# Second layer: the four input rows shared by consecutive blocks are copied on chip by VectorE

## The chip, the core and the metric

The kernel runs on one core of one Trainium2 chip. The time is the device time of one launch in microseconds; it took 5670.4 us in the median of 3 runs (5669.43 to 5674.16). The profiled execution took 5670.9 us, of which the profile's span is 5669.2.

## What is computed

Two layers of "group norm, convolution, add to the input" on x of shape (8, 32, 512, 512), fp32. The second layer, which the change touches, is

```python
# x: the result of layer 1
v = _gn(x)                                            # 16 groups
feat = jnp.einsum('bihw,oi->bohw', v, conv_w) + conv_b[None, :, None, None]
filt = jnp.einsum('kh,bchw,lw->bckl', Ph, feat, Pw)   # 5 x 5 bins of feat
# depthwise 5x5 convolution of feat with its own pooled filter, padding 2
out = conv_general_dilated(feat, filt, groups=B * C)
x = x + out
```

The first layer is a quantised 3x3 convolution with the same frame; it and the group statistics end at about 2400 us and are left as they are.

## The kernel before

**Blocks.** `depthwise` goes through the eight images one after the other, in pairs (p the pair, e the image within it). Images are numbered 0 to 7 here. An image is cut into 9 blocks (N = BLOCKS) of ROWS_OUT = 57 output rows; block i needs ROWS_IN = 61 input rows, r0 = 57 i - 2 on. So the last four rows of a block are the first four of the next. Block 0 has no rows above (two rows are zeroed), block 8 loads 58 and zeroes three. The rows lie in `c_x` (`xt`), which has two slots, [128 partitions, slot, 61 rows, 128 columns] in fp32: 32 channels times 4 quarters of a row's width. A block is loaded by `load_block` (L864) with four DMA issues, one for each quarter (L869), on SyncE's queue, and its semaphore `c_x1_loaded` counts all four.

**Steps.** Each block has 8 steps s. In step s of group j the engines do the pointwise part of block j and the banded (depthwise) part of block j - 1:

- ScalarE: `high` (L1052) turns a part of 16 columns of `c_x` into fp16 (`c_z`), three steps ahead; it evacuates the pointwise product to `feat` (L1065) and half of the banded product to `c_xr` (L1074).
- VectorE: `low` (L1087) makes the rest of that part's fp16 split, two steps ahead; the low half of `feat` (L1114); the other half of `c_xr` (L1121).
- TensorE: 24 matmuls of the pointwise part (L1139 to L1141), then 36 of the banded part (L1160), for which the filter table `c_tt` is the weights. Two banded tiles (`c_tps`) alternate.
- GpSimd: two DMA issues a step that add `c_xr` to the output in memory (L1011).
- SyncE: `load_x1` (L962) loads block j + 2 in group j. It waits until `zl_done` shows that all eight "low" parts of the block in that slot are done, and then issues the four DMAs.

The order on each engine is that of the program; a wait at the head of an engine's queue stands ahead of all that follows. ScalarE in step s issues: feat, `high` for the part three steps ahead, the c_xr evacuation, and in group N (the last banded block of an image, where block 0 of the next image is the pointwise one) after steps 1, 3, 5 and 7 a quarter of the next image's filter table (`load_table`, L958 and L959, on ScalarE's DMA queue).

**The lines around the change.** The part for block j + 1 is `high(j + 1, 0)` in step 5 of group j and `low(j + 1, 0)` in step 6. SyncE's load and its wait:

```python
            if (e, j) not in ((0, 0), (0, 1)):
                eng.wait_ge(zl_done, count(p, e, STEPS * N, STEPS * (j - 1)) + START)
            de, i = own(j)
            load_block(eng, buffers, x_slot(e, j), x1v[e + de::2][p, :, :, :, :], i)
```

The first two blocks of image 0 are loaded earlier, in the stage that makes the statistics (`statistics_of_x1`), by the same `load_block`. The pair loop is a hardware loop over p for the first three pairs; the last pair is written out behind it.

Of the kernel before, what the change touches and what calls it, by code (L numbers as in the profile page):

```python
# [32 lines left out]
ROWS_IN, ROWS_OUT = 61, 57  # L33
# [6 lines left out]
STEPS = 8  # L40
# [161 lines left out]
START = 1  # L202
# [656 lines left out]
def rows_in(i):  # L859

    return (2 if i == 0 else 0), min(ROWS_IN, H + 2 - ROWS_OUT * i)


def load_block(eng, buffers, slot, x1, i):  # L864

    lo, hi = rows_in(i)
    r0 = ROWS_OUT * i - 2
    for q in range(Q):
        eng.dma_start(buffers.xt[C * q:C * q + C, slot, lo:hi, :], x1[q, :, r0 + lo:r0 + hi, :]).then_inc(buffers.x1_loaded[slot], 16)  # L869


def depthwise(nc, nb, k, rstd, buffers, table_d, bias_d, out):
# [6 lines left out]
    with ExitStack() as ctx:  # L879
# [3 lines left out]
        sem = Counted(nc, ctx)  # L883
        xt, z, feat = buffers.xt, buffers.z, buffers.feat
# [8 lines left out]
        t_loaded = [sem(f"c_t_loaded{i}") for i in range(4)]  # L893

        zero_rows = sem("c_zero_rows")
        zh_done, zl_done = sem("c_zh_done"), sem("c_zl_done")
        conv_done, fh_done, fl_done = sem("c_conv_done"), sem("c_fh_done"), sem("c_fl_done")
        band_done, even_out, odd_out = sem("c_band_done"), sem("c_even_out"), sem("c_odd_out")
# [1 line left out]
        begun = sem("c_begun")  # L900
        N = BLOCKS
        TILES = N * STEPS
        assert TILES % XR_SLOTS == 0
        last_rows = H - ROWS_OUT * (N - 1)

# [8 lines left out]
        x1v = out.rearrange("b c h (q w) -> b q c h w", q=Q)  # L914
# [6 lines left out]
        def count(p, e, each, n):  # L921

            return p * (2 * each) + (e * each + n)

        def own(j):
            return j // N, j % N

        def another(p, e):

            return not (isinstance(p, int) and p == PAIRS - 1 and e == 1)  # L930
# [13 lines left out]
        def x_slot(e, j):  # L944
            return (e * N + j) % 2

        def loads_of(p, e, j):

            return p * (N * Q * 16) + ((e * N + j) // 2 + 1) * (Q * 16)
# [12 lines left out]
        def load_x1(eng, p, e, j):  # L962

            if (e, j) not in ((0, 0), (0, 1)):
                eng.wait_ge(zl_done, count(p, e, STEPS * N, STEPS * (j - 1)) + START)
            de, i = own(j)
            load_block(eng, buffers, x_slot(e, j), x1v[e + de::2][p, :, :, :, :], i)

        block = ctx.enter_context(nc.Block())

# [1 line left out]
        def _(sp):  # L972

            def load_last_edge(p, e):

                sp.dma_start(tt[EDGE:EDGE + 1, :, :, :, :].rearrange("k o t w m -> k o (t w m)"),
                             bias_d[2:3, e::2, :, :][:, p, :, :]).then_inc(edge_loaded, 16)

            def group(p, e, j, pointwise, banded):
# [3 lines left out]
                for s in range(STEPS):  # L983
# [3 lines left out]
                    if banded and j == 3 and s == 2:  # L987

                        sp.wait_ge(band_done, count(p, e, TILES, STEPS) + START)
                        load_last_edge(p, e)  # L990
# [5 lines left out]
        def _(pool):  # L996
            pool.wait_ge(begun, START)

            def group(p, e, j, pointwise, banded):
# [5 lines left out]
                for s in range(STEPS):  # L1005
                    m = STEPS * (j - 1) + s
                    n, r0 = rows_out(j - 1), ROWS_OUT * (j - 1)
                    pool.wait_ge(odd_out, count(p, e, TILES, m + 1) + START)
                    pool.wait_ge(even_out, count(p, e, TILES, m + 1) + START)
                    for lo, hi in ((0, SPLIT), (SPLIT, n)):  # L1010
# [4 lines left out]
            for m in range(XR_SLOTS):  # L1015
                pool.wait_ge(stored[m], nb * (TILES // XR_SLOTS) * 32 + 16)

# [22 lines left out]
        def wait_slot(eng, p, e, m):  # L1040
            eng.wait_ge(stored[m % XR_SLOTS], count(p, e, TILES // XR_SLOTS * 32, m // XR_SLOTS * 32) + 16)

        @block.scalar
        def _(act):
            def high(p, e, j, part):
                act.wait_ge(x1_loaded[x_slot(e, j)], loads_of(p, e, j))
                if j in (0, N - 1, N) and part == 0:
                    act.wait_ge(zero_rows, count(p, e, 2, 2 if j == N - 1 else 3 if j == N else 1) + START)

                if (e, j) != (0, 0) or part >= Z_SLOTS:  # L1050
                    act.wait_ge(conv_done, count(p, e, TILES, STEPS * j + part - Z_SLOTS + 1) + START)
                act.activation(split_part(0, j, part), positions(e, j, part), ACT.Identity, scale=scale_of(e, j)).then_inc(zh_done, 1)  # L1052

            def group(p, e, j, pointwise, banded):
                if not banded:
                    for part in range(Z_SLOTS):
                        high(p, e, 0, part)
                elif pointwise:

                    act.wait_ge(band_done, count(p, e, TILES, STEPS * (j - 1)) + START)  # L1060
                for s in range(STEPS):
                    if pointwise:
                        act.wait_ge(conv_done, count(p, e, TILES, STEPS * j + s + 1) + START)
                        dst = feat[0:MAIN, (e * N + j) % 2, 0, :, 1:FP - 1].rearrange("p o (q j) -> p o q j", q=Q)[:, :, :, 8 * s:8 * s + 8]
                        act.activation(dst, cps[0:MAIN, s % 2, :, :].rearrange("p j (q o) -> p o q j", q=Q), ACT.Identity).then_inc(fh_done, 1)  # L1065
                        nxt = ahead(p, e, j, s + 3)
                        if nxt is not None:
                            high(p, e, *nxt)
                    if banded:
                        m = STEPS * (j - 1) + s  # L1070
                        wait_slot(act, p, e, m)
                        act.wait_ge(band_done, count(p, e, TILES, m + 1) + START)
                        res, conv = half_out(m, rows_out(j - 1), 1)
                        act.activation(res, conv, ACT.Identity, scale=1.0 / FS).then_inc(odd_out, 1)  # L1074
                        if pointwise and j == N and s % 2:

                            load_table(act, p, e + 1, s // 2)

            act.wait_ge(begun, START)
            run(act, group)  # L1080

        @block.vector
        def _(dve):
            def low(p, e, j, part):

                dve.wait_ge(zh_done, count(p, e, STEPS * N, STEPS * j + part + 1) + START)
                dve.scalar_tensor_tensor(split_part(1, j, part), positions(e, j, part), scale_of(e, j), split_part(0, j, part),  # L1087
                                         ALU.mult, ALU.subtract).then_inc(zl_done, 1)

            def group(p, e, j, pointwise, banded):  # L1090
                if not banded:

                    dve.tensor_copy(rs[:, 0:1], rstd[:, 0:1])
                    dve.memset(xt[:, 0, 0:2, :], 0.0).then_inc(zero_rows, 1)
                    low(p, e, 0, 0)
                    low(p, e, 0, 1)
                for s in range(STEPS):
                    if pointwise and s == 3 and j == N - 2:

                        dve.wait_ge(zl_done, count(p, e, STEPS * N, STEPS * (N - 2)) + START)  # L1100
                        dve.memset(xt[:, x_slot(e, N - 1), rows_in(N - 1)[1]:, :], 0.0).then_inc(zero_rows, 1)
                    if pointwise and s == 3 and j == N - 1 and another(p, e):

                        dve.wait_ge(zl_done, count(p, e, STEPS * N, STEPS * (N - 1)) + START)
                        dve.memset(xt[:, x_slot(e, N), 0:2, :], 0.0)
                        dve.tensor_copy(scale_of(e, N), rstd[:, e + 1::2][:, bass.ds(p, 1)]).then_inc(zero_rows, 1)
                    if pointwise:
                        nxt = ahead(p, e, j, s + 2)
                        if nxt is not None:
                            low(p, e, *nxt)  # L1110
                        dve.wait_ge(fh_done, count(p, e, TILES, STEPS * j + s + 1) + START)
                        hi, lo = (feat[0:MAIN, (e * N + j) % 2, t, :, 1:FP - 1].rearrange("p o (q j) -> p o q j", q=Q)[:, :, :, 8 * s:8 * s + 8]
                                  for t in range(2))
                        dve.tensor_tensor(lo, cps[0:MAIN, s % 2, :, :].rearrange("p j (q o) -> p o q j", q=Q), hi,  # L1114
                                          ALU.subtract).then_inc(fl_done, 1)
                    if banded:
                        m = STEPS * (j - 1) + s
                        wait_slot(dve, p, e, m)
                        dve.wait_ge(band_done, count(p, e, TILES, m + 1) + START)
                        res, conv = half_out(m, rows_out(j - 1), 0)  # L1120
                        dve.tensor_scalar(res, conv, 1.0 / FS, None, ALU.mult).then_inc(even_out, 1)  # L1121

            dve.wait_ge(begun, START)
            run(dve, group)

        @block.tensor
# [112 lines left out]
```

## Time and profile before

| | before |
|---|---|
| median of 3 runs | 5670.4 us |
| profiled execution | 5670.9 us |
| its span | 5669.2 us |
| first layer and statistics | to about 2405 us |
| second layer | about 2405 to 5669 us |
| TensorE, VectorE, ScalarE, GpSimd busy | 90%, 81%, 71%, 20% |

The page gives busy time, slices of the span and the costliest groups. Other views answer questions on it: the busy time of each engine in chosen stretches, who waited for whom, the instructions in order of time, and the DMA queues in a stretch. Queue q1 is SyncE's (here the block loads), q10 ScalarE's (here the filter tables), q0 GpSimd's (here the stores). A queue's share is the time that its packets took, over 16 engines' time in the stretch; packets overlap, so shares can add up to more than 100%.

### The profile page before, as it was taken

What the parts mean: (1) busy time and instruction counts of PE and PEld (TensorE: products, weight loads), DVE (VectorE), ACT (ScalarE), POOL (GpSimd) and SP (SyncE); (2) the same over time, 40 slices, a digit from 0 to 9 for tenths busy, and PEclk for the clock granted to TensorE, in tenths of its full rate; (3) what the DMA queues carried; (4) which work ended last, traced back from release to release, by engine and by line L of the source; (5) the groups of instructions that cost most, each with busy time, mean ns of one, the idle gap of its engine ahead of it and who ended that gap; (6) DMA issues with size and microseconds to landing.
All of it is one profiled execution on the core that took longest, in us unless ns stands there. A gap on an engine that the chain in (4) does not pass through costs nothing.

```text
span 5669.2 us, 109907 instructions
## 1 busy us (share of the span) xinstructions
PE 5107.7 (90%) x43664; PEld 3715.5 (66%) x43848; DVE 4593.1 (81%) x5377; ACT 4025.6 (71%) x2541; POOL 1154.5 (20%) x1311
## 2 busy tenths in 40 slices
PE   1989898989898989199999899899899899899899
PEld 0434343434343434089889799889799799799798
DVE  6989898989898976588778688778688688688786
ACT  1767676767676767088778688778688688688786
POOL 0000000000000000123333233333233233233233
PEclk9999999999999999599999999999999999999999
DMA  7979797979797964499999999999999999999997
GB/s 284 372 291 395 279 406 282 405 280 398 287 383 302 371 236 201 119 190 182 189 191 188 190 181 177 197 181 186 183 189 183 199 178 180 194 187 186 199 182 120
DMA packets 829155, 1349.81 MB, mean 238 GB/s; under 512 B 60474, under 2 KB 618810, under 8 KB 751418
## 3 DMA queue, kind: packets, MB, share of 16 engines
q0 software_dynamic: 184704, 537.09, 40.7%
q1 hardware_dynamic: 618882, 617.89, 38.6%
q10 hardware_dynamic: 25024, 187.38, 10.1%
q8 instruction: 365, 5.98, 0.4%
q14 instruction: 180, 1.47, 0.1%
HBM read 803.24 MB, written 538.84 MB: 237 GB/s over the span
## 4 chain that ended last, share of the span: by engine, by line
PE 47%; DMA 5%; SPq 3%; DVE 1%; issue 1%; ACT 1%; ACTq 0%; POOL 0%; DVEq 0%; POOLq 0%
PE c_tps L1160 35%; DMA c_x<-out_dram 5%; PE c_cps L1139 4%; PE c_cps L1140 4%; PE c_cps L1141 4%; SPq L869 3%; DVE c_z L1087 1%; DVE c_feat L1114 0%; ACT c_z L1052 0%; ACT c_feat L1065 0%; ACT c_xr L1074 0%; ACTq L958 0%; DVE c_xr L1121 0%; POOL out_dram L1011 0%; ACTq L959 0%
## 5 line engine op out<-in xcount | busy, mean ns | idle before, releaser
L1160 PE MATMUL c_tps<-c_feat,c_tt 123*128 123x256 f16 (+1 forms) x20736 | 2402.9, 274 | 125.7 <-ACT c_xr L1074 116.7
L1160 PEld LDWEIGHTS c_tps<-c_feat,c_tt 123*128 123x128 f16 (+1 forms) x20736 | 2006.5, 98 | 395.3 <-issue 128.2
L508 PE MATMUL b_ps<-b_xq,w0main 128*128 128x512 bf16 x8984 | 1991.7, 381 | 160.0 <-ACT b_haloq L442 150.1
L508 PEld LDWEIGHTS b_ps<-b_xq,w0main 128*128 128x128 bf16 x9168 | 891.5, 97 | 1255.2 <-ACT b_haloq L442 131.1
L1011 POOL DMA_DIRECT2D out_dram<-c_xr x1152 | 1060.8, 1071 | 2272.1 <-DVE c_xr L1121 1755.0
L1052 ACT ACTIVATE c_z<-c_x,c_rs 128x976 f16<-128x976 f32 x576 | 1150.7, 1998 | 254.5 <-DMA c_x<-out_dram 170.1
L1087 DVE SCALAR_TENSOR_TENSOR c_z<-c_x,c_rs,c_z 128x976 f16<-128x976 f32 x576 | 1106.6, 1921 | 138.1 <-ACT c_z L1052 118.2
L1121 DVE TENSOR_SCALAR c_xr<-c_tps 57x1024 f32<-57x1024 f32 (+1 forms) x576 | 701.2, 1217 | 518.2 <-PE c_tps L1160 452.0
L450 ACT ACTIVATE b_q<-b_ps,q_bias 128x1024 int8<-128x1024 f32 x512 | 567.2, 1110 | 599.2 <-PE b_ps L508 554.1
L1074 ACT ACTIVATE c_xr<-c_tps 57x1024 f32<-57x1024 f32 (+1 forms) x576 | 638.5, 1109 | 424.7 <-PE c_tps L1160 399.2
L1065 ACT ACTIVATE c_feat<-c_cps 122x1024 f16<-122x1024 f32 x576 | 822.6, 1428 | 131.5 <-PE c_cps L1141 99.6
L1139 PE MATMUL c_cps<-w_high,c_z 128*128 128x128 f16 x4608 | 808.1, 220 | 70.8 <-DVE c_z L1087 43.5
L1114 DVE TENSOR_TENSOR c_feat<-c_cps,c_feat 122x1024 f16<-122x1024 f32 x576 | 810.4, 1407 | 39.8 <-ACT c_feat L1065 38.3
L1141 PE MATMUL c_cps<-w_high,c_z 128*128 128x128 f16 x4608 | 806.2, 220 | 0.0
L1140 PE MATMUL c_cps<-w_low,c_z 128*128 128x128 f16 x4608 | 805.8, 220 | 0.0
L576 DVE SCALAR_TENSOR_TENSOR b_x<-b_q,b_x 128x2048 f32<-128x2048 int8 x256 | 581.8, 2284 | 205.3 <-ACT b_q L450 205.2
L587 DVE BATCH_NORM_STATS2 b_stats<-b_x 128x6 f32<-128x408 f32 (+5 forms) x1520 | 645.4, 501 | 3.9
L630 POOL DMA_DIRECT2D out_dram<-b_x x128 | 68.2, 533 | 2208.9 <-DVE b_cols L591 2195.7
L424 ACT ACTIVATE b_x<-b_x,b_affine 128x4096 int8<-128x4096 f32 x128 | 485.3, 3792 | 42.3 <-DVE b_affine L543 40.6
L1139 PEld LDWEIGHTS c_cps<-w_high,c_z 128*128 128x128 f16 x4608 | 451.8, 98 | 79.1 <-DVE c_z L1087 43.6
L431 ACT ACTIVATE b_xq<-b_x 128x4096 bf16<-128x4096 int8 x128 | 462.2, 3611 | 1.1
L1140 PEld LDWEIGHTS c_cps<-w_low,c_z 128*128 128x128 f16 x4608 | 453.2, 98 | 6.4
(140 smaller groups left out, 1399.5 us busy)
## 6 DMA issues: line engine op xcount, KB each, us to landing
out_dram<-b_x POOLq DMA_DIRECT2D x128, 2048.0 KB, 8.1
out_dram<-c_xr POOLq DMA_DIRECT2D x576, 384.0 KB, 7.7
c_x<-out_dram SPq DMA_DIRECT2D x224, 976.0 KB, 21.4
b_stream<-in_x_dram SPq DMA_DIRECT2D x168, 1024.0 KB, 9.8
b_x<-in_x_dram ACTq DMA_DIRECT2D x138, 1024.0 KB, 9.1
b_x<-in_x_dram SPq DMA_DIRECT2D x138, 1024.0 KB, 8.8
out_dram<-c_xr POOLq DMA_DIRECT2D x512, 72.0 KB, 9.0
c_tt<-table_scratch ACTq DMA_DIRECT2D x56, 576.0 KB
```

The source lines that it names most:

```text
L508: last = pe.matmul(ps[:, g % 3, j, :], k.w0main[:, y, d, :, :].rearrange("p o r -> p (o r)"), row(2 * i + j + y - 1)[:, d:d + W], start=(y ...
L587: dve.bn_stats(st[:, i * NG + g, :], xt[:, s, a:z, lo:hi])
L1011: pool.dma_start(out[e::2][p, 4 * s:4 * s + 4, r0 + lo:r0 + hi, :].rearrange("c h w -> h c w"), xr_rows(m, lo, hi), accum_op=ALU.add).then ...
L1052: act.activation(split_part(0, j, part), positions(e, j, part), ACT.Identity, scale=scale_of(e, j)).then_inc(zh_done, 1)
L1065: act.activation(dst, cps[0:MAIN, s % 2, :, :].rearrange("p j (q o) -> p o q j", q=Q), ACT.Identity).then_inc(fh_done, 1)
L1087: dve.scalar_tensor_tensor(split_part(1, j, part), positions(e, j, part), scale_of(e, j), split_part(0, j, part), ALU.mult, ALU.subtract). ...
L1114: dve.tensor_tensor(lo, cps[0:MAIN, s % 2, :, :].rearrange("p j (q o) -> p o q j", q=Q), hi, ALU.subtract).then_inc(fl_done, 1)
L1121: dve.tensor_scalar(res, conv, 1.0 / FS, None, ALU.mult).then_inc(even_out, 1)
L1139: pe.matmul(dst, zh, wh, start=True, stop=False)
L1140: pe.matmul(dst, zh, wl, start=False, stop=False)
L1141: last = pe.matmul(dst, zl, wh, start=False, stop=True)
L1160: last = pe.matmul(tps[:, s % 2, o % 4, :], tt[0:rows, o, tp, 2 * d:2 * d + 2, :].rearrange("k w m -> k (w m)"), feat[0:rows, (e * N + i) ...
```

## The change

`load_block` gets a number of rows to skip; a block that is not an image's first leaves out its first four (HALO = 61 - 57). In step 6 of group j VectorE copies rows 57 to 60 of the other slot (block j + 1) over rows 0 to 3 of the slot of block j, for block j + 2. Ahead of it VectorE waits for `zl_done` of block j's last part; behind it a new semaphore `copied` goes up, for which ScalarE waits ahead of a block's first `high` part. No copy is made for an image's block 0. The two blocks that are loaded ahead of the layer still bring all their rows.

```diff
-def load_block(eng, buffers, slot, x1, i):
+def load_block(eng, buffers, slot, x1, i, skip=0):
     lo, hi = rows_in(i)
+    lo = max(lo, skip)
     r0 = ROWS_OUT * i - 2
...
+        copied = sem("c_copied")
...
+        HALO = ROWS_IN - ROWS_OUT
...
-            load_block(eng, buffers, x_slot(e, j), x1v[e + de::2][p, :, :, :, :], i)
+            load_block(eng, buffers, x_slot(e, j), x1v[e + de::2][p, :, :, :, :], i, skip=HALO if i else 0)
+
+        def copies(j):
+
+            return j if j < N else j - 1
...
                 act.wait_ge(x1_loaded[x_slot(e, j)], loads_of(p, e, j))
+                if part == 0 and j % N:
+
+                    act.wait_ge(copied, count(p, e, N - 1, copies(j)) + START)
...
                     low(p, e, 0, 1)
+                    dve.sem_inc(copied, 1)
...
                         if nxt is not None:
                             low(p, e, *nxt)
+                        if s == 6 and (j + 2 < N or another(p, e)) and j + 2 != N:
+
+                            dve.wait_ge(zl_done, count(p, e, STEPS * N, STEPS * (j + 1)) + START)
+                            dve.tensor_copy(xt[:, x_slot(e, j), 0:HALO, :], xt[:, x_slot(e, j + 1), ROWS_OUT:ROWS_IN, :]).then_inc(copied, 1)
                         dve.wait_ge(fh_done, count(p, e, TILES, STEPS * j + s + 1) + START)
```

## Rows read from the trace of the kernel before

**Rows 1.** The page: busy us (share) xinstructions; DMA issues with KB, us to landing.

```profile
PE 5107.7 (90%) x43664; PEld 3715.5 (66%) x43848; DVE 4593.1 (81%) x5377; ACT 4025.6 (71%) x2541; POOL 1154.5 (20%) x1311
...
c_x<-out_dram SPq DMA_DIRECT2D x224, 976.0 KB, 21.4
```

**Rows 2.** Stretches: us, busy (instructions) of PE, PEld, DVE, ACT, POOL; PEclk, DMA, GB/s.

```profile
2764.40:3169.60 405.20, 385.22 (x4322) 350.07 (x4321) 319.39 (x220) 315.98 (x218) 132.58 (x145) 0.98 1.00 188
3169.60:3580.70 411.10, 387.16 (x4322) 351.56 (x4321) 319.79 (x220) 315.68 (x218) 132.54 (x145) 0.97 0.98 185
...
3733.30:3987.20 253.90, 253.90 (x2882) 232.15 (x2881) 213.22 (x148) 210.61 (x145) 88.41 (x97) 1.00 0.98 183
...
3630.00:3640.00 10.00, 2.29 (x33) 2.02 (x31) 1.22 (x1) 0.00 (x0) 0.00 (x0) 0.72 1.12 218
```

**Rows 3.** Waits from 2480 us on: us in total, times, longest.

```profile
ACT c_z L1052 <- DMA c_x<-out_dram: 166.4, 12, 17.9
PE c_tps L1160 <- ACT c_xr L1074: 116.7, 17, 12.5
```

**Rows 4.** ScalarE in time, image 3; then its c_x wait around image 2's start.

```profile
3641.33 1.93 ACT L1052 ACTIVATE c_z<-c_x,c_rs 128x976 f16<-128x976 f32 x1 [17.91 <-DMA c_x<-out_dram]
...
3694.33 1.93 ACT L1052 ACTIVATE c_z<-c_x,c_rs 128x976 f16<-128x976 f32 x1 [10.10 <-DMA c_x<-out_dram]
...
  DMA c_x<-out_dram: 17.6, 1
```

**Rows 5.** DMA queues, 3736 to 3766 us (one block load): packets, MB, share.

```profile
q1 hardware_dynamic: 7831, 4.03, 66.2%
```

**Rows 6.** SyncE's DMA queue in order of time: start, us, line, issues.

```profile
3581.35 21.37 SPq L869 DMA_DIRECT2D c_x<-out_dram  x4
...
3633.59 46.03 SPq L869 DMA_DIRECT2D c_x<-out_dram  x3
```

**Rows 7.** DMA queues, 3612 to 3628 us.

```profile
q10 hardware_dynamic: 273, 2.24, 67.9%
q0 software_dynamic: 405, 0.68, 25.6%
q1 hardware_dynamic: 435, 0.22, 11.4%
```

**Rows 8.** q1 in 3581.3:3628, 3634.5:3636.5, 5261.3:5263.6, 4453.6:4454.9.

```profile
q1 hardware_dynamic: 6771, 3.44, 37.8%
...
q1 hardware_dynamic: 535, 0.27, 48.8%
...
q1 hardware_dynamic: 511, 0.26, 42.5%
...
q1 hardware_dynamic: 501, 0.25, 71.9%
```

**Rows 9.** q1 in 3636.5 to 3648 and in 3685.3 to 3690.6.

```profile
q1 hardware_dynamic: 3753, 1.91, 88.7%
...
q1 hardware_dynamic: 524, 0.26, 18.3%
```

**Rows 10.** VectorE: groups (busy us, mean ns, idle before); feat's low half in time.

```profile
L763 DVE COPY f_bins<-f_rows 128x200 f32<-128x200 f32 x1 | 0.3, 264 | 0.0
...
L250 DVE COPY s_gs_mean<-s_ps 128x8 f32<-128x8 f32 x1 | 0.2, 165 | 0.0
...
L1121 DVE TENSOR_SCALAR c_xr<-c_tps 57x1024 f32<-57x1024 f32 x47 | 57.3, 1218 | 39.1 <-PE c_tps L1160 39.1
...
3647.07 1.41 DVE L1114 TENSOR_TENSOR c_feat<-c_cps,c_feat 122x1024 f16<-122x1024 f32 x1 [1.90 <-ACT c_feat L1065]
...
3698.84 1.41 DVE L1114 TENSOR_TENSOR c_feat<-c_cps,c_feat 122x1024 f16<-122x1024 f32 x1 [0.66 <-ACT c_feat L1065]
```

**Rows 11.** One step inside image 3: a "low" part and the two store issues.

```profile
3753.02 1.92 DVE L1087 SCALAR_TENSOR_TENSOR c_z<-c_x,c_rs,c_z 128x976 f16<-128x976 f32 x1
...
3753.85 1.84 POOL L1011 DMA_DIRECT2D out_dram<-c_xr  x2 [3.44 <-DVE c_xr L1121]
```

## What the change is expected to do, ahead of the run

> **What bounds the kernel now.** I read the page first, then the busy time by stretch, then the waits, and only then the transfers. The page's first part shows TensorE (PE) busy 90% of the span, VectorE (DVE) 81%, ScalarE (ACT) 71% [rows 1]. The change touches only the second layer, from about 2405 us on, so the question is what sets the pace there. The stretch view answers it: inside an image PE is busy 253.9 of 253.9 us at a granted clock of 1.00, which is 2.4 GHz [rows 2]. A block of 8 steps takes 42.3 us there (253.9 / 6), and nothing but PE can make it shorter. Nine such blocks are 381 us, yet the images take 405.2 to 411.1 us [rows 2]. The missing 24 to 30 us are lost where one image passes into the next: in the 10 us from 3630 PE is busy 2.29, and with PE standing still the granted clock falls to 0.72 [rows 2].
>
> The waits say why. ACT waits 166.4 us in 12 waits for the block loads (c_x), PE 116.7 us for ACT's c_xr [rows 3]. These are one event each: ACT's queue stands at the first "high" part of a block whose rows have not landed, and behind it stand the evacuations that PE needs. In the order of time, in image 3: block 1's part starts at 3641.33 after 17.91 us of waiting, block 2's at 3694.33 after 10.10 us [rows 4]. The same pair stands at images 1, 3, 5, 6, 7; at images 2 and 4 (p advances in the hardware loop) only the first wait stands, 17.6 us at image 2 [rows 4], and PE loses time to "issue" instead. The sum is 7 first and 5 second waits.
>
> Why are those loads late? A load may start when the slot's last "low" part is done, some 42 us before its rows are wanted. Inside an image it needs 30 us: 7831 packets on SP's queue in 30 us [rows 5]. At the change of image ACT also issues the next filter table. SP's load of block 1 is issued at 3581.35 and the last three issues of block 2's load, from 3633.59 on, last 46.03 us together [rows 6]. While table packets (q10) are in flight, the load's queue (q1) gets 435 packets in 16 us, 27 per us, beside 405 of the stores (q0) and 273 large ones of the table [rows 7]; inside an image it got 261 per us. The engines hand out turns about evenly, and a table packet carries 2.24 MB / 273 = 8.2 KB against 512 bytes. This is the place in which a shorter load can pay.
> The Trainium skill (DMA: Bandwidth & Descriptors, Queues, rings and completion order) says that each DMA engine goes round the queues that have work and changes over only at packet boundaries; the near-equal counts of q0 and q1 agree.
>
> **The change, part by part.** *Removed:* four rows of the load of blocks 1 to 8 of each image (58 to 54 rows in block 8), 63 loads in all, since the first two blocks are loaded whole ahead of the layer. Each issue of 976 KB becomes 912 KB [rows 1], and a load of four issues loses 4 x 128 = 512 of its 7808 packets. Inside an image that ends a load 512 / 261 = 2 us sooner, ahead of a need that is already met: worth nothing.
>
> *First wait of a change of image.* The load of block 1 ends in the stretch just behind the table's second quarter. Its last 512 packets took the 2.0 us from 3634.5 (535 packets on q1); at image 7, the last, they took 2.3 us, and at image 5, the shortest, 1.3 us [rows 8]. The seven are 2.4, 2.4, 1.9, 1.9, 1.3, 1.6 and 2.3 us, 13.8 us in all (counted packet by packet from the load's issue; rows 8 have three of them). As ACT starts when the load has landed (3641.33, some 5 us behind those packets, as before), this comes off the end one for one. The floor is what the packets cost all 16 engines if the time just goes to another queue's work that must be done first: 66.2% x 30 us / 7831 = 2.54 ns a packet [rows 5], 1.3 us for 512, 9 us for seven. I take 13.8.
>
> *Second wait.* Block 2's load stands in the same queue, so by its end 1024 packets fewer have gone. But ACT issues the last two quarters of the table from its resumed queue (the third right behind block 1's part), and with the first wait shorter by 2 us they come 2 us sooner. The stretch in which the load runs nearly alone gets shorter: 3753 packets in 11.5 us, 326 per us [rows 9], so 650 packets are lost there and 1024 - 650 = 374 are gained. At the end of this load 524 packets took 5.3 us [rows 9], 99 per us; over the five images the last 512 took 3.1 to 5.4 us, 4.3 in the mean. 374 packets are then 3.1 us by that pace, and 0.95 us by the 2.54 ns floor. I take 2.0 us, midway, since stores share that end: 5 x 2.0 = 10 us. Images 2 and 4 have no second wait, and gain only the first.
>
> *Added: the copy.* 63 copies of 128 x 512 fp32 on DVE, at step 6 behind the "low" part. No row has this shape. The nearest are an fp32 copy of 200 columns in 264 ns and one of 8 in 165 ns: (264 - 165) / 192 = 0.52 ns per column over a fixed 161 ns. From below, were the fixed part hidden by the running queue, 512 x 0.52 = 0.27 us; from above, the evacuation moves 1024 columns from PSUM in 1218 ns, 0.61 us for 512 [rows 10]. I take the copies' own line, 161 + 512 x 0.52 = 0.43 us. What hides it: DVE stands idle 39.1 us in 47 steps ahead of its evacuation (c_xr), 0.83 us a step or 6.6 us a block, and the tile it empties is only wanted by PE two steps on. At a change of image DVE is the engine that catches up, but there the copy falls into waits for ACT: 1.90 us behind block 1's part, 0.66 us behind block 2's [rows 10]. Cost nothing; 0.61 us would cost nothing either, as even then it is under 0.66. Were all cover gone, 63 x 0.43 = 27 us.
>
> *Added: the waits.* DVE's wait for zl_done ahead of the copy is for its own "low" parts of a step before; behind it stand the "lo" half of feat and the c_xr evacuation, for which PE waits. It holds no one. ACT's wait for the copy comes 7 steps behind that copy; behind it stand ACT's z part, evacuation and, at a change of image, the table issues. SP's queue is not moved: the load does not wait for the copy, which writes rows that the load leaves alone. GpSimd (POOL) gets no new instruction.
>
> *Sum* against the profiled execution (5670.9 us, a span of 5669.2 and 1.7 around it; the median of the runs is 5670.4, the same within 0.01%): 5670.9 - 13.8 - 10 = **5647 us**, with its own bounds 9 + 5 = 14 us (5657) and 7 x 2.4 + 5 x 3.1 = 32 us (5639).
>
> **The rivals.** *The freed turns go elsewhere (no change).* If the end of a late load is set by the queues' total work, and the earlier table takes the rest back at the second load, only the first waits' floor stays: 5671 - 9 = 5662; with the packets as many as before (rows cut, transfers not smaller) 5671. For it: the DMA engines are 98% busy even inside an image [rows 2]. Against it: the load is what ends last in every one of the 12 waits.
>
> *The load gets out from under the table (much faster).* In the table's stretch 512 packets cost 512 / 27 = 19 us; if the shorter load ended there instead of behind it, the first wait of 17 us would be nearly gone, 7 x 15 = 105 us, 5566. By the counts it does not: 6771 of its packets are gone at 3628 [rows 8], and 7296 are wanted. A milder form, in which block 2's load gains its whole 5 us and block 1's 3.6 us (6.6% of 55 us), gives 7 x 3.6 + 5 x 5 = 50 us, 5621.
>
> *Copy and store issue block each other (slower).* POOL issues its two stores of a step in 1.84 us, and the copy would start behind the "low" part of 1.92 us, in the last 0.75 us of that pair [rows 11]. If one had to wait for the other, a copy would last 0.61 + 0.75 = 1.36 us, 0.5 over the idle of its step. It decides only where DVE's 6.6 us a block are used up or the c_xr tile comes over two steps late; then 63 x 1.36 = 86 us come on and 24 go, 5733. If only the changes of image suffer, two copies each, it is 14 x 1.36 = 19 us, 5666.
> The Trainium skill (SBUF — State Buffer, Who interferes with whom) has this as a rule that speaks against the change: an fp32 copy on VectorE holds the port pair that GpSimd needs to write descriptors. By it the stores would be late at each of 63 copies; no row of before has such a copy beside a store issue.
>
> **How the numbers follow.** A measurement of this kernel tells 0.2% (11 us) from no change. Forecast (5639 to 5657): 0.58. Freed turns go elsewhere, transfers not smaller: 0.16, within 0.2%. Copies exposed at the changes of image only: 0.08, half of it still over 0.2% faster. Much faster: 0.09. Slower: 0.09. Faster is 0.58 + 0.09 + 0.04 + 0.03 (the first rival's fast end) = 0.74, slower 0.09, the rest 0.17. The range takes in the mild fast case and no change: 5622 to 5674.
>
> **What would show it.** Right: images of 400 to 403 us where they were 405 to 406, and some 409 where 411; ACT's waits for c_x at 7 x 15 and 5 x 6 us or so; block loads of 912 KB; copies of 0.3 to 0.6 us with DVE's idle ahead of c_xr shorter by as much; PE still gapless inside images. Wrong: gaps in PE inside images (the copy or POOL), a second wait as long as before, waits at other blocks, or a first wait shorter by more than 4 us.

## The result, and the profile after

The changed kernel takes **5647.9 us** (median of 7 runs, 5641.7 to 5654.5) against 5670.4 us (7 runs, 5669.2 to 5674.2): a ratio of 0.9961, 95% interval 0.9949 to 0.9972, some 22 us faster. Its profiled execution has a span of 5645.0 us, 24.2 us under that of before. The forecast was 5647 us; the runs of the changed kernel scatter over 13 us, so the last microseconds of the agreement are luck.

The page of the changed kernel, with the lines that answer to [rows 1] (busy us, DMA issues), and the line of SyncE's queue:

```profile
PE 5116.4 (91%) x43848; PEld 3714.2 (66%) x43848; DVE 4613.7 (82%) x5440; ACT 4027.9 (71%) x2541; POOL 1153.2 (20%) x1311
...
q1 hardware_dynamic: 586626, 601.37, 37.4%
...
out_dram<-c_xr POOLq DMA_DIRECT2D x576, 384.0 KB, 7.6
c_x<-out_dram SPq DMA_DIRECT2D x220, 912.0 KB, 20.2
```

The issues are 912 KB now. On q1 586,626 packets went, where the page of before has 618,882: 32,256 fewer, exactly 63 x 512. The change does what it says.

The stretches that answer to [rows 2]: images 1 to 4, then the inside of image 3 (us; busy and instructions of PE, PEld, DVE, ACT, POOL; PEclk, DMA, GB/s), with the standstill of PE at the change of image:

```profile
2764.70:3167.70 403.00, 386.77 (x4324) 350.97 (x4322) 322.18 (x228) 316.31 (x217) 132.41 (x145) 0.97 0.97 184
3167.70:3576.20 408.50, 387.37 (x4322) 351.61 (x4320) 322.48 (x228) 316.30 (x218) 132.47 (x145) 0.97 0.97 181
3576.20:3977.40 401.20, 386.94 (x4323) 351.08 (x4322) 322.34 (x228) 316.23 (x218) 132.48 (x145) 0.98 0.98 184
3977.40:4385.60 408.20, 388.34 (x4321) 352.07 (x4320) 322.32 (x228) 316.08 (x218) 132.36 (x145) 0.97 0.97 181
3723.30:3977.40 254.10, 254.10 (x2883) 232.35 (x2882) 215.08 (x153) 210.97 (x146) 88.40 (x97) 1.00 0.96 178
...
3629.00:3639.00 10.00, 1.77 (x9) 1.28 (x10) 2.23 (x2) 3.81 (x3) 1.24 (x2) 0.60 0.94 188
```

Images 1 and 2 took 405.2 and 411.1 us and take 403.0 and 408.5. Inside an image nothing moved: PE is busy 254.1 of 254.1 us, six blocks of 42.35. All of the gain lies at the changes of image. The waits that answer to [rows 3], from 2480 us on:

```profile
ACT c_z L1062 <- DMA c_x<-out_dram: 143.8, 12, 15.7
...
DVE c_z L1097 <- ACT c_z L1062: 114.0, 12, 13.1
...
PE c_tps L1175 <- ACT c_xr L1084: 92.4, 17, 10.8
```

The same 12 waits stand, 143.8 us long instead of 166.4, and PE's wait behind them 92.4 instead of 116.7. That is 24.3 us less idle time of PE, the whole of the 24.2 us of span. ScalarE at image 3's change, as in [rows 4]:

```profile
3634.04 1.93 ACT L1062 ACTIVATE c_z<-c_x,c_rs 128x976 f16<-128x976 f32 x1 [15.12 <-DMA c_x<-out_dram]
...
3684.96 1.95 ACT L1062 ACTIVATE c_z<-c_x,c_rs 128x976 f16<-128x976 f32 x1 [8.08 <-DMA c_x<-out_dram]
```

Both waits are a little shorter, 17.9 to 15.1 us and 10.1 to 8.1 us, and neither is gone.

The copy, in VectorE's order of time: a step 6 inside image 3 with the store issues of GpSimd beside it, and the two at the change of image:

```profile
3769.61 1.95 DVE L1097 SCALAR_TENSOR_TENSOR c_z<-c_x,c_rs,c_z 128x976 f16<-128x976 f32 x1
3771.49 0.40 DVE L1125 COPY c_x<-c_x 128x512 f32<-128x512 f32 x1
3771.82 1.39 DVE L1129 TENSOR_TENSOR c_feat<-c_cps,c_feat 122x1024 f16<-122x1024 f32 x1
3773.65 1.22 DVE L1136 TENSOR_SCALAR c_xr<-c_tps 57x1024 f32<-57x1024 f32 x1 [0.44 <-PE c_tps L1175]
...
3637.79 0.44 DVE L1125 COPY c_x<-c_x 128x512 f32<-128x512 f32 x1
3639.65 1.42 DVE L1129 TENSOR_TENSOR c_feat<-c_cps,c_feat 122x1024 f16<-122x1024 f32 x1 [1.43 <-ACT c_feat L1075]
...
3688.74 0.44 DVE L1125 COPY c_x<-c_x 128x512 f32<-128x512 f32 x1
3689.50 1.42 DVE L1129 TENSOR_TENSOR c_feat<-c_cps,c_feat 122x1024 f16<-122x1024 f32 x1 [0.31 <-ACT c_feat L1075]
```

```profile
3770.33 1.84 POOL L1018 DMA_DIRECT2D out_dram<-c_xr  x2 [3.06 <-DVE c_xr L1136]
```

In each of the three places the copy shortens an idle time and no more: the evacuation still waits 0.44 us for PE, and behind the two late parts the low half of feat still waits for ACT, 1.43 us where it waited 1.90, and 0.31 where it waited 0.66. The first of these copies ran inside the time of the two store issues (1.84 us, as in [rows 11]). Over the whole layer a copy overlaps 67 store issues; they last 1.152 us each in the mean, and the same 67 issues in the kernel before last 1.150 us.

### The profile page after: what moved, and what is told of

It reads as the page before. It is cut to its first block, busy times and chain, and to the rows that moved or that the text cites. A ratio compares the mean times of both kernels' runs of the same rounds, so it can differ in the third digit from the quotient of the medians.

```text
span 5645.0 us, 110206 instructions
## 1 busy us (share of the span) xinstructions
PE 5116.4 (91%) x43848; PEld 3714.2 (66%) x43848; DVE 4613.7 (82%) x5440; ACT 4027.9 (71%) x2541; POOL 1153.2 (20%) x1311
## 3 DMA queue, kind: packets, MB, share of 16 engines
q1 hardware_dynamic: 586626, 601.37, 37.4%
## 4 chain that ended last, share of the span: by engine, by line
PE 47%; DMA 5%; SPq 2%; issue 1%; DVE 1%; ACT 1%; ACTq 0%; POOL 0%; DVEq 0%; POOLq 0%
PE c_tps L1175 35%; DMA c_x<-out_dram 5%; PE c_cps L1154 4%; PE c_cps L1155 4%; PE c_cps L1156 4%; SPq L870 2%; DVE c_z L1097 0%; DVE c_feat L1129 0%; ACT c_z L1062 0%; ACT c_feat L1075 0%; ACTq L961 0%; ACT c_xr L1084 0%; DVE c_xr L1136 0%; POOL out_dram L1018 0%; ACTq L962 0%
## 5 line engine op out<-in xcount | busy, mean ns | idle before, releaser
L1175 PE MATMUL c_tps<-c_feat,c_tt 123*128 123x256 f16 (+1 forms) x20736 | 2403.3, 275 | 103.2 <-ACT c_xr L1084 92.4
```

Of the source, the lines that this page charges most:

```text
L1175: last = pe.matmul(tps[:, s % 2, o % 4, :], tt[0:rows, o, tp, 2 * d:2 * d + 2, :].rearrange("k w m -> k (w m)"), feat[0:rows, (e * N + i) ...
```

## The experiments

All runs stand beside runs of the kernel before on the same chip. The differences from the kernel before are between the medians of one group, in which it stands at 5670 to 5672 us.

**The two halves of the change, each alone.** First the short loads without the copy:

```diff
-dve.wait_ge(zl_done, count(p, e, STEPS * N, STEPS * (j + 1)) + START)
-dve.tensor_copy(xt[:, x_slot(e, j), 0:HALO, :], xt[:, x_slot(e, j + 1), ROWS_OUT:ROWS_IN, :]).then_inc(copied, 1)
+dve.sem_inc(copied, 1)
```

> The loads of blocks 1 to 8 leave out their first four rows and nothing is copied in their place, so these four rows hold what an earlier block left: that part of the second layer is not computed rightly. VectorE still raises the semaphore. Theory A (the shorter load is worth about 24 us at the changes of image, the copy costs nothing): the same time as the changed kernel, 5641 to 5655 us. Rival (the copy costs part of what the load gives): faster than the changed kernel by up to 63 x 0.42 = 27 us, about 5621 to 5640 us.

Measured: 5646.9 us (5640.6 to 5649.2, ratio 0.9962, 0.9949 to 0.9976). It is the changed kernel's time to 1 us. Then the copy with whole loads:

```diff
-            load_block(..., i, skip=HALO if i else 0)
+            load_block(..., i)
...
-dve.tensor_copy(xt[:, x_slot(e, j), 0:HALO, :], xt[:, x_slot(e, j + 1), ROWS_OUT:ROWS_IN, :]).then_inc(copied, 1)
+dve.tensor_copy(spare, xt[:, x_slot(e, j + 1), ROWS_OUT:ROWS_IN, :]).then_inc(copied, 1)
```

> Whole loads of 61 rows as before; VectorE copies the same four rows at the same place, into a tile that this layer no longer uses. Theory A (the copy is hidden): 5670 us, within 4 us of the kernel before. Rival (the copy is exposed at each change of image, 14 x 0.42 to 14 x 1.36 us): 5676 to 5690 us. Rival (exposed everywhere): 5697 us.

Measured: 5668.0 us, ratio 1.0000 (0.9990 to 1.0009). The copy costs nothing that can be measured.

**How much more copying would be covered.** Four further copies, each waited for, ahead of the real one:

```diff
+for n in range(4):
+    dve.tensor_copy(spare, xt[:, x_slot(e, j + 1), ROWS_OUT:ROWS_IN, :]).then_inc(extra, 1)
+    dve.wait_ge(extra, count(p, e, 4 * (N - 1), 4 * (copies(j + 2) - 2) + n + 1) + START)
 dve.tensor_copy(xt[:, x_slot(e, j), 0:HALO, :], ...).then_inc(copied, 1)
```

> The changed kernel with the copy done five times in a row at its place (four of them into an unused tile, each waited for), about 5 x 0.42 + 4 x 0.07 = 2.4 us of VectorE instead of 0.42. Theory A (VectorE's idle time of 6.6 us a block and the two tiles of c_tps cover it inside an image; at a change of image the gaps of 1.9 and 0.7 us do not): 7 x 0.5 + 5 x 1.7 = 12 us over the changed kernel, 5655 to 5667 us, with TensorE still gapless inside images. Rival (a copy costs once it is longer than the 0.83 us of its step): 63 x 1.6 = 100 us over it, about 5750 us.

Measured: 5649.8 us (5645.2 to 5654.6), 2 us over the changed kernel with ranges that overlap. Inside image 3:

```profile
3725.20:3979.30 254.10, 254.10 (x2883) 232.36 (x2882) 222.64 (x173) 210.76 (x146) 89.67 (x98) 1.00 0.95 178
```

VectorE is busier (222.64 against 215.08 us) and PE still has no gap. A copy of five times the length is longer than its step's idle time of 0.83 us, so inside an image it is not the step's idle time that counts; the idle time of the block and the two tiles in turn cover it, as expected. The 12 us that I gave it for the changes of image did not come in the median. In the trace part of it is there (waits from 2480 us on):

```profile
PE c_tps L1180 <- ACT c_xr L1086: 86.2, 13, 10.4
...
PE c_tps L1180 <- DVE c_xr L1141: 8.9, 4, 2.8
...
PE c_tps L1180 <- DVE c_feat L1134: 4.3, 4, 1.7
```

PE now waits 13.2 us for VectorE, where it waited 1.8 us in the changed kernel, but its waits for ACT are 6.2 us shorter than the 92.4 us there. Why they are shorter was not followed up. The five copies also show in GpSimd's store issues (ns, shortest, median and longest; the changed kernel, then this run):

```profile
L1018 POOL DMA_DIRECT2D out_dram<-c_xr x1152: 862/958/1292, 2446.7 to 5635.6; - x192
...
L1020 POOL DMA_DIRECT2D out_dram<-c_xr x1152: 862/970/1460, 2446.1 to 5641.4; - x192
```

The same 67 issues that lasted 1.150 us in the mean in the kernel before last 1.306 us beside five copies. One copy leaves them as they were; a row of copies does not.

**Where the gain comes from.** The short loads only for the two blocks whose loads stand beside the table, and no copy:

```diff
-            load_block(..., i, skip=HALO if i else 0)
+            load_block(..., i, skip=HALO if i in (1, 2) else 0)
```

> Only the loads of blocks 1 and 2 of an image leave out their four rows (which then hold old values); blocks 3 to 8 are loaded whole, and nothing is copied. Theory A (only the two loads that stand beside the filter table matter): all of the gain, 5641 to 5653 us. Rival (the gain comes from less DMA traffic all along): a quarter of it, about 5665 us.

Measured: 5648.2 us, ratio 0.9964 (0.9950 to 0.9978). That is the changed kernel's time within the scatter: the gain is in those loads, and the other six blocks of each image give nothing that can be measured. Then the table's own share, with ScalarE's table loads cut to 64 values a partition (the lines in which its loader differs from `load_table`):

```diff
-    src = bass.AP(..., ap=[[1, hi - lo], [1, 8 * TROW]])
-    dst = tt[ROWS_IN * a + lo:ROWS_IN * a + hi, 8 * g:8 * g + 8, :, :, :]
+    src = bass.AP(..., ap=[[1, hi - lo], [1, PR]])
+    dst = tt[ROWS_IN * a + lo:ROWS_IN * a + hi, 8 * g, 0, 0, :]
```

> The kernel before, but the table loads of images 1 to 7 that ScalarE issues bring 64 values a partition instead of 6144 (same number of issues and counts; the second layer then works with wrong filters). Theory A (the waits for block loads exist only because the filter table's large packets stand between the load's small ones): no waits for c_x, images at 381 us but for the loop's own gap at two of them, 5671 - 170 = about 5500 us. Rival (the loads are late of themselves, since the DMA engines are 98% busy): most waits stay, above 5600 us.

> The same edit in the changed kernel. Theory A (the gain lies only where a load meets the table): the change is now worth nothing, the same time as the kernel before with little tables within 5 us, about 5500 us. Rival (shorter loads help wherever DMA is busy): about 24 us faster than that one.

Measured: 5515.8 us in the kernel before, 5519.8 us in the changed one (ratios 0.9727, 0.9711 to 0.9743, and 0.9732, 0.9716 to 0.9748). Image 1 and image 2 of the first, image 1 of the second:

```profile
2767.00:3148.20 381.20, 381.11 (x4323) 348.33 (x4321) 319.94 (x220) 316.16 (x217) 132.57 (x145) 1.00 0.97 184
3148.20:3538.20 390.00, 383.59 (x4323) 349.87 (x4321) 319.85 (x220) 315.96 (x218) 132.61 (x145) 0.99 0.96 180
```

```profile
2766.40:3148.00 381.60, 381.23 (x4324) 348.44 (x4322) 322.71 (x228) 316.52 (x218) 132.44 (x145) 1.00 0.96 178
```

With next to no table in the way there is no wait for c_x at all, although the DMA engines are nearly as busy over the image as before (0.97 and 0.96, where they were 1.00 and 0.98); PE has 381.11 of 381.20 us; and the change is worth nothing. The 16 us over my 5500 are partly the loop's own gap, about 9 us at each of images 2 and 4 (390 us against 381).

**How the gain grows with the rows left out.** No copy, 8, 12 and 16 rows left out (`skip=8`, `skip=12`, `skip=16` in the same place).

> As the run with the trimmed loads and no copy, but eight rows are left out, 1024 packets a load (rows that are needed and not loaded hold old values). Theory A (what counts is where the load's last packets stand against the filter table's): 1024 packets before its end the first load of a change of image stands just at the edge of the table's stretch (6771 were gone at 3628 in the kernel before, 6784 are wanted), so the first waits get shorter by about 8 us each and not by 4; the table then comes 8 us sooner onto the second load, whose waits get longer by 3 to 5 us: 7 x 8 - 5 x 4 = 36 us, about 5635 us, with first waits near 9 us and second waits near 14. Rival (each row is worth the same): both waits shorter by 4 us each, 48 us, 5622 us.

> Loads without twelve rows and no copy (needed rows hold old values). The first load of a change of image has 6272 packets and would end near 3611 on the clock of the kernel before, in time for its need at 3624. Theory A (position against the table counts): first waits gone, second waits 10 us each and perhaps at images 2 and 4 too, 166 - 70 = 96 us off, about 5575 us. Rival (each row is worth the same 6 us, as the totals of 4 and 8 rows say): 5670 - 74 = 5597 us with both waits still there.

> Loads without sixteen rows and no copy (needed rows hold old values), 5760 packets. With twelve rows out, 6085 of 6272 packets had gone when the table's first packets came, 28 us behind the block's start, and the last 187 took 20 us. Theory (a load that is through before the table begins is not late at all): the first waits are gone, as 5760 are through at 26 us, so ScalarE waits for c_x only at the second loads; 5597 - 44 us, less some us that the second waits grow: 5553 to 5575 us. Rival (6 us a row, whatever the position): 5573 us, with first waits of about 4 us left at every image.

Measured, with ScalarE's waits for a block load in each profiled run (us in all; the row of 4 is the run of the short loads alone):

| rows left out | median us | less than before | first waits | second waits |
|---|---|---|---|---|
| 0 | 5670.4 | | 118.8 | 47.6 |
| 4 | 5646.9 | 23.5 | 100.7 | 41.7 |
| 8 | 5620.2 | 50.2 | 71.9 | 50.4 |
| 12 | 5597.4 | 74.3 | 49.2 | 48.8 |
| 16 | 5579.2 | 91.0 | 14.8 | 48.7 |

With 8 and with 12 rows one of the twelve waits goes by another name in the view, as a matmul ended in the same moment:

```profile
ACT c_z L1062 <- PE c_cps L1155: 8.3, 1, 8.3
...
ACT c_z L1062 <- PE c_cps L1155: 9.0, 1, 9.0
```

At both, the block's load landed 0.16 us before the part began, so they are counted in the table.

The rival's totals are right up to 12 rows: about 6 us a row. Its picture is not. It has both waits shrink alike; at image 3 they are, for 8 rows and then for 12:

```profile
3622.30 1.93 ACT L1062 ACTIVATE c_z<-c_x,c_rs 128x976 f16<-128x976 f32 x1 [12.01 <-DMA c_x<-out_dram]
...
3674.02 1.93 ACT L1062 ACTIVATE c_z<-c_x,c_rs 128x976 f16<-128x976 f32 x1 [9.92 <-DMA c_x<-out_dram]
```

```profile
3610.97 1.93 ACT L1062 ACTIVATE c_z<-c_x,c_rs 128x976 f16<-128x976 f32 x1 [8.77 <-DMA c_x<-out_dram]
...
3662.65 1.93 ACT L1062 ACTIVATE c_z<-c_x,c_rs 128x976 f16<-128x976 f32 x1 [9.29 <-DMA c_x<-out_dram]
```

The first wait falls from 17.91 to 12.01 and 8.77 us, the second stays near 10, and the table shows the same for the sum over all images: from 8 rows on only the first waits get shorter. So my shape was right (the first load gains, the second gains nothing more) and my sizes were wrong twice: the second wait did not grow to 14 us, and with 12 rows out the first did not vanish. Why it did not can be read in the queues of that run, first from the load's issue (3559.4) to 3586.8 us, then from there to 3604 us, the table's stretch:

```profile
q1 hardware_dynamic: 6140, 3.11, 53.4%
...
q10 hardware_dynamic: 305, 2.62, 75.1%
q0 software_dynamic: 549, 0.89, 31.4%
q1 hardware_dynamic: 162, 0.08, 2.7%
```

Of the load's 6272 packets all but some 150 had gone by 3586.8 us (the queue's 6140 can hold a few of another transfer); the rest are these 162, in 17 us, 9 per us. The table's first packet went at 3584.9 us. A load that misses the table's start by some 3% of its packets crawls through the whole of it. With 16 rows out (5760 packets) ScalarE waits 8 times instead of 11: at images 2, 4, 5 and 7 the first wait is gone, at 1, 3 and 6 some of it is left (3.3, 6.7 and 4.8 us). Neither theory had that mixture, and the time of 5579.2 us is above both their forecasts, 5553 to 5575 and 5573 us.

**A version that beats both.** If the table's packets hurt because they take turns with the load's, they can be put behind them in the same queue. SyncE issues the table: quarters 1 and 2, block 2's load (two steps sooner in its program, to stand between them), quarters 3 and 4.

```diff
-                    if s == 6 and pointwise and (j + 2 < N or another(p, e)):
+                    if s == (4 if j == N else 6) and pointwise and (j + 2 < N or another(p, e)):
                         load_x1(sp, p, e, j + 2)
+                    if banded and pointwise and j == N and s % 2:
+                        sp.wait_ge(band_done, count(p, e, TILES, STEPS * (N - 1) + s + 1) + START)
+                        load_table(sp, p, e + 1, s // 2)
...
-                        if pointwise and j == N and s % 2:
-                            load_table(act, p, e + 1, s // 2)
```

> The changed kernel, complete, with the table of the next image issued by SyncE instead of ScalarE: quarters 1 and 2, then the load of block 2, then quarters 3 and 4, all in the queue of the block loads. Theory A (a load is late because table packets take turns with it): block 1's load stands ahead of all table packets in its own queue, so the first waits go (7 x 14 = 100 us); the second load stands behind half of the table and waits at least as long as now, since the engines are full: 5560 to 5600 us. Rival (the queue only moves the wait: tables land too late, TensorE waits for them, or SyncE's issue holds everything): 5640 us or more.

> The kernel before, complete (whole loads, no copy), with the table issued by SyncE in the same order as in the run with the changed kernel. Theory A (with the table in the same queue nothing crawls, and rows only cost their share of the engines' time, 1.3 us a load of 512 packets, two loads a change of image): slower than the changed kernel with the same edit by 7 x 2.6 = 18 us, 5631 us. Rival (rows no longer matter once the first wait is gone): 5613 us.

> The changed kernel, complete, quarters 1 and 2 of the table from SyncE behind block 1's load, quarters 3 and 4 from ScalarE as before. The run with all four from SyncE lost 79 us to TensorE's waits for the table. Theory A (no first wait; quarters 3 and 4 reach TensorE in time, but take turns with block 2's load, which is late again by 12 us or more): about the same as with all four, 5600 to 5625 us. Rival (the wait was only for the late quarters): 5560 us.

Measured: 5612.8 us (5607.6 to 5619.7, ratio 0.9899, 0.9883 to 0.9916) in the changed kernel, 35 us under it; 5627.2 us (ratio 0.9928, 0.9912 to 0.9945) in the kernel before; 5616.3 us (ratio 0.9902, 0.9885 to 0.9918) with only quarters 1 and 2 moved. The waits of the first two:

```profile
PE c_tps L1175 <- DMA c_tt<-bias_scratch: 79.3, 7, 15.6
```

```profile
PE c_tps L1160 <- DMA c_tt<-bias_scratch: 94.7, 7, 19.7
```

No wait for c_x is left in either; PE waits for the table instead, once a change of image. I had expected the second load to be late; it was the table, and 5612.8 us lies above my 5560 to 5600. With the wait in its new place the short loads are still worth 14.4 us, where I had 18 from the engines' time for 1024 packets. Leaving quarters 3 and 4 on ScalarE only turns that wait back into waits for c_x (82.9 us in 7).

## Why the prediction was right, step by step

- **What bounds the kernel** (PE inside an image, two late loads at a change of image): right. The run on blocks 1 and 2 and the two runs with small tables show it.
- **First waits, 13.8 us.** They add up to 118.8 us in the kernel before and 104.3 us after: 14.5 us. Single images are not as forecast: their waits fell by 0.5, 2.6, 2.8, 2.5, 3.3 and 3.7 us and rose by 0.9 at image 7, where I had 1.3 to 2.4 each. But one execution cannot tell that: with the same whole loads image 7 waits 14.7 us in one trace and 16.7 in another (the copy alone), with the same short loads 15.6, 12.2 and 11.3 us (the changed kernel, the short loads alone, five copies). The sum is 118.8 and 119.6 us in the two traces with whole loads, and 104.3, 100.7, 100.3 and 107.5 us in the four with short ones (the last from the run on blocks 1 and 2), 16 us less in the mean. So the size is about right, and its last microseconds are luck. That a load gives back the time of its last 512 packets holds at most as a mean over seven.
- **Second waits, 10 us.** 47.6 us before (166.4 - 118.8) and 39.5 after: 8.1 us, inside the 5 to 15.5 us of the bounds; but 41.7 us with the short loads alone, 47.9 with five copies and 37.2 in the run on blocks 1 and 2, against 46.1 with the copy alone. In the mean of these traces the second waits give 5 us where I had 10, and the first 16 where I had 13.8: the total came out closer than its two terms. That part of their gain is taken back is supported by 8 to 16 rows, where they get no shorter at all; that the table's later quarters do it, as they come sooner, was argued and not tested alone, and the size of what is taken back was too large when I carried it on to 8 rows. The sign "5 x 6 us" did not follow from the sum either, which leaves 5 x 7.5; measured, they are 5 x 7.9.
- **The copy.** 0.43 us forecast, 0.42 us measured (0.404 to 0.469 in 63). The agreement is partly luck: of the two rows behind the line, the one of 8 columns reads `s_ps`, which lies in PSUM (the memory that TensorE writes to), the one of 200 columns reads SBUF as the copy does. Cost nothing: right, by the run with the copy alone, and five cost 2 us, which is within the scatter.
- **The waits added**, and SyncE's queue: no wait for the copy appears in the trace.
- **No change, since the freed turns go elsewhere:** excluded; the floor of 9 us for the first waits is not what they gave. **Much faster:** the place was right (a load that is through before the table), but its condition is harder than the text has it: even 12 rows do not meet it. **Copy and store issue block each other:** not seen with one copy. The copy at 3771.49 ran inside a pair of store issues of 1.84 us, as long as the pair in [rows 11], and the stores land after 7.6 us, where the page of before has 7.7. The Trainium skill (SBUF — State Buffer, Who interferes with whom) would have one of the two stand still. Here neither was longer, and the measurement decides; beside five copies in a row the store issues were 0.16 us longer in the mean, far less than the 2.3 us that five copies take.
- **Even turns between the queues.** They held in the stretch of [rows 7] for q1 and q0, and not in general: from 3612 to 3628 us of the changed kernel q1, q0 and q10 sent 644, 878 and 226 packets, and with 12 rows out 162, 549 and 305. So 27 packets per us is no fixed price of a row beside the table.
- **The scatter.** The runs of the changed kernel spread over 13 us, those of the kernel before over 5 us beside them. That is no effect of the change: beside the other runs the kernel before spreads over 10 to 15 us.

## What to carry to other kernels

A transfer of many small packets that shares the DMA engines with one of few large packets is worth shortening only where the two meet: 7% fewer rows on two loads of nine gave the whole gain. From 8 rows on it was the load ahead of the table that gained, and not the one behind. Before cutting such a transfer, look whether the large one can go behind it in the same queue: that alone gave 43 us, against the cut's 22, and the two together 59. A copy on an engine with idle time in each block was free here as long as the block's idle time covered it, even where its step's did not.

## What the runs showed of the hardware that I had not expected

- Beside table packets of 8 KB the last packets of a load went at 9 per us (162 in 17 us) where a fuller queue got 27 per us [rows 7] and a load inside an image 261. Whether these last packets sit on a few of the 16 engines was not looked at.
- With small tables the DMA share stays at 0.97 and nothing waits for a load. A DMA share near 1 does not tell whether a load is late.
- An fp32 copy of 128 x 512 on VectorE takes 0.42 us beside GpSimd's store issues. One copy leaves the issues at 1.15 us; with five in a row they take 1.31 us, the longest 1.46 us where none was over 1.29 before.
